# Half stages of a sort on TensorE, replay order, a row sum on ScalarE, and GpSimd in a neighbour softmax

## The chip, the cores and the metric

One Trainium2 chip; the program runs on one core. The metric is the device time of one execution, in microseconds (us).

## The reference

The input x has 1,024 maps (16 x 64) of 128 x 128 numbers. Two layers follow one another.

- Layer 0, "trend attention": each row of a map is normalised (LayerNorm), its mean is taken off again, and for all pairs of rows n, m of one map `score = -(q2[n] + k2[m] - 2*qk[n,m])` is computed, minus the squared distance of the rows. The 128 x 128 scores of a map are ranked against each other, the weight is `-log(rank/n)` divided by its row sum, and the weighted rows pass two linear maps and are added to x.
- After it comes a token recurrence: LayerNorm, a matrix, a batch norm over all tokens, then `y = sigmoid(wx[t] + y @ V.T)` along 8,192 tokens (64 maps of 128 rows) for 16 images at once.
- Layer 1: a 3 x 3 neighbour attention per pixel: `logits = q * (k_tap + emb_tap)` for nine taps, softmax over the taps, a sum weighted by the values v. A second recurrence like the first ends the program.

All arithmetic is float32.

## The kernel before

The program `program` (L1732) runs its parts one after the other.

**Distances, sort, replay, mixing.** 128 maps are one batch, one map per partition; there are 8 batches. `ranks` (L798) treats one batch. Distances are symmetric, so a map has 8,192 keys (`SLOTS`) per partition. They are sorted by a network of 91 stages `(p, k)` (`network`, L74): p doubles from 1 to 4096, and within a pass k falls from p to 1. Each stage is done in two halves h = 0, 1 of the keys; `halves` (L678) lists the 181 half stages, with n compared pairs each (1,024 to 2,048). While p is under 4096 the halves are independent; in the last pass (p = 4096, stages 78 to 90) they overlap, and `needed` (L695) makes each half of a stage wait for both of the stage ahead. A half stage is a mask (which pairs are to be swapped, L954, VectorE), the minima (L958) and the maxima (L959), written to the other key buffer. Where `by_tensor` (L707) says so, the mask is made otherwise: TensorE subtracts in chunks of at most 512 pairs (two products with the identity and its negative, L907 and L908, into one of four PSUM banks), and ScalarE turns each chunk into the mask with a Relu (L1044). ScalarE also copies the keys that a stage leaves out (L1033). Minima and maxima of the next stage wait until TensorE has read the keys that they overwrite (`diffed`), and until the copies of the stage ahead are there (`passed`). Each mask is stored to DRAM by SP from a ring of eight.

The **replay** ("unsort", L963 to L986) runs the stages backwards on the int16 places, to give each key its rank. SP brings each mask back (L855), ScalarE copies the lower element of each pair away (`kept`, L1056), VectorE does two predicated copies (L979, L982). VectorE takes both halves of a stage together: the L979 of both, then the L982 of both. Halves come in the order 1, 0 (the list reversed). `unsort_needed` (L700) says after which earlier half a half may start: in the last pass half 0 needs only half 0 and half 1 needs both.

**What is put beside it.** Work of other batches is put at fixed places of these lists (slots; slot 181 is the first of the replay) by `beside`. The distances of the next batch (`Distances`, L300; 8 pairs of rounds of 8 maps, a pair each `DIST_EVERY` = 20 slots from slot 4) run beside the sort: row statistics (VectorE, `moments`), GpSimd's power, normalising (ScalarE, L377), a second set of row statistics of the normalised rows (`second_mean`, L359, VectorE: 8 BATCH_NORM_STATS and 7 small instructions), centring (L386), transposes (L414), three evictions (L394 to L396), products (L424, L427), and `finish` (L398), which adds the row's squared norm and stores to `dist_tile` in eight instructions of 128 x 128. The mixing of the batch before (`Mixing`, L490; 16 pairs of rounds) runs beside the replay: pair i starts at slot `MIX_FIRST + MIX_EVERY * i` = 190 + 9i, its loads are issued by SP, ScalarE's `widen` (L541) waits for them one slot later, `values` (L550) comes three slots later and waits for VectorE's `scales` (L601), and so on until `finish` (L603) nine slots later. With the first pair SP also loads the keys of the next batch (L486). The first batch's distances (`first_distances`, L431) and the last mixing (`last_mixing`, L618) have nothing beside them. `restart` (L1709) clears the sort's semaphores after each batch. Batches 1 to 6 are the body of one loop.

**Recurrences.** `scan` (L1197) is a chain over 8,192 steps: a product with V (L1377, TensorE) and a sigmoid (L1410, ScalarE), 32 steps in a chunk; `over_all` (L1215) peels the first and last four chunks and loops over the rest, four chunks (128 steps) in a body, on every engine.

**Neighbour attention.** `neighbours` (L1441) works through 128 tiles of 8 rows x 128 pixels on 128 channels (1,024 numbers per partition). VectorE's body for tile n: `weigh(n-1)` (L1612: nine taps times the values, three instructions of 3,072), `logits(n)` (L1624: nine instructions of 1,024, from `k_tile` in SBUF and q in PSUM; then the maximum over the taps in four instructions, L1632; then the maximum is subtracted in three instructions of 3,072, L1636), `finish(n-1)` (L1643 to L1654: the division and the residual). ScalarE: `guess(n-1)` (log and exp of the sum of the exponentials, with two table loads), `copies(n+1)` (k and v out of PSUM, L1561), `exps(n)` (three of 3,072, L1568). TensorE: `sums(n-1)` (L1536: the nine exponentials added in PSUM, 18 products of 512 columns, then the nine weighted values, 18 more), `products(n+1)` (L1520, L1524: k, v, q). GpSimd does nothing here. `logits(n)` waits for all of the products of its tile.

```python
def by_tensor(p, k, h):
    return h == 1 and k >= 64                                        # L709
...
pe.matmul(diff, c.ident[:, :], lo, start=True, stop=False)           # L907
pe.matmul(diff, c.minus_ident[:, :], hi, start=False, stop=True)     # L908
...
for part in range(3):                                                # L1634
    e = slice(3 * part, 3 * part + 3)
    dve.tensor_tensor(taps[:, e, :], taps[:, e, :],
                      c.tap_max[:, :].unsqueeze(1).to_broadcast([P, 3, PIXELS]), ALU.subtract)
```

Of the kernel before, what the change touches and what calls it, by code (L numbers as in the profile page):

```python
# [299 lines left out]
class Distances:  # L300


    def __init__(self, c, x, batch):
        self.c, self.s, self.x, self.batch = c, c.dist_sems, x, batch
        self.out = as_rows(c.dist_band)
        self.rows = (c.norm, c.norm_odd)
        self.first, self.second, self.third = GROUP + 5, 3, GROUP + 7
        self.steps = self.first + self.second + self.third
        self.pairs_before = batch * (ROUNDS // 2)
# [49 lines left out]
    def second_mean(self, dve, i, u):  # L359
# [11 lines left out]
    def normalise(self, act, i, u):  # L371
# [26 lines left out]
    def finish(self, act, i, u):  # L398
        c, s = self.c, self.s
        act.wait_ge(s["dist_out"][u], (self.pairs_before + i + 1) * 32)  # L400
        for h in range(2):
            act.wait_ge(s["gram"], self.round(i, u) * 2 + h + 1)
            for j in range(HALF):
                m = HALF * h + j
                act.activation(c.dist_tile[u][:, m, :], c.bank[2 + h][:, j * N:(j + 1) * N], ACT.Identity,
                               bias=c.q_norm[u][:, m:m + 1]).then_inc(s["dist_done"], 1)
# [287 lines left out]

def needed(before, p, h):  # L695
# [11 lines left out]
def by_tensor(p, k, h):  # L707

    return h == 1 and k >= 64  # L709
# [79 lines left out]
MIX_FIRST, MIX_EVERY = 190, 9  # L789
# [8 lines left out]
def ranks(nc, c, batch, mix, dist):  # L798
# [8 lines left out]
    places = c.places[:, :].rearrange("q (n i) -> q n i", i=BAND)  # L807
    uses = [len(range(r, total, RING)) for r in range(RING)]
# [7 lines left out]
    with nc.Block() as block:  # L816

        @block.sync
        def _(sp):
# [30 lines left out]
            for j in range(total):  # L850
                i = total - 1 - j
# [69 lines left out]
        def _(dve):  # L921
# [44 lines left out]
            while j < total:  # L966

                stage, both = work[total - 1 - j][0], []
                while j < total and work[total - 1 - j][0] == stage:
                    _, p, k, h, n = work[total - 1 - j]  # L970
# [19 lines left out]
        def _(act):  # L990
# [57 lines left out]
            for j in range(total):  # L1048
                _, p, k, h, n = work[total - 1 - j]
# [10 lines left out]
def unsort_schedule():  # L1060

    work = halves()[::-1]
# [134 lines left out]
def scan(nc, c, src, dst, normed, layer):  # L1197
# [32 lines left out]
    with nc.Block() as block:  # L1230
# [173 lines left out]
        def _(act):  # L1404
            def body(act, d, q, n, first, last):
                u = q % 2
                for k in range(STEPS_IN):
                    e = columns(k)
                    act.wait_ge(s["pre_ready"], n * STEPS_IN + k + 1)
                    act.activation(c.scan_y[u][:, e], c.bank[u][:, e], ACT.Sigmoid).then_inc(s["y_ready"], 1)  # L1410

            over_all(act, body)
# [4 lines left out]
TAPS = 9  # L1417
CHANNELS = 8
# [22 lines left out]
def neighbours(nc, c, normed, x2, x3):  # L1441
# [12 lines left out]
    steps_front, steps_back = TAPS + 4, 3 + 4  # L1454

# [11 lines left out]
    with nc.Block() as block:  # L1467
# [45 lines left out]
        def _(pe):  # L1513
            def products(n, u, arrived):

                tile = c.normed_tile[u]
                pe.wait_ge(s["conv_in"][u], arrived)
                for i, (kind, r0, rows) in enumerate(pieces):
                    pe.wait_ge(s["kv_copied"], n * len(pieces) + i + 1)
                    pe.matmul(c.bank[4 + i % 2][:, 0:rows * L], c.conv_w[:, kind, :], tile[:, r0:r0 + rows, :],  # L1520
                              start=True, stop=True).then_inc(s["kv"], 1)
                pe.wait_ge(s["logits_done"], n + 1)
                for h in range(2):
                    last = pe.matmul(c.bank[h][:, :], c.conv_w[:, 0, :], tile[:, 1 + 4 * h:5 + 4 * h, :], start=True, stop=True)  # L1524
                last.then_inc(s["kqv_done"], 1)

            def sums(n, u):
                pe.wait_ge(s["exp_done"], 3 * n + 3)
# [350 lines left out]
```

## Time and profile before

| | us |
|---|---|
| median of 3 runs (35239.48 to 35247.85) | 35245.89 |
| the profiled execution's own time | 35259.09 |
| its span, first to last instruction | 35257.0 |
| busy: TensorE / VectorE / ScalarE / GpSimd | 21785.3 / 24255.3 / 11877.0 / 1835.5 |
| sort and replay, 8 batches, from the first L942 to the last L982 | 359 to 17,069 |
| recurrence of layer 0 | 17,822 to 23,300 |
| neighbour attention | 23,300 to 29,500 |
| recurrence of layer 1 | 29,776 to 35,251 |

The span is one profiled execution; all durations of the prediction are its. It took 13.2 us more than the median. "Idle before" is the time in which an engine had nothing to do ahead of an instruction, with what ended it; "issue" is a wait for which the profile shows no releaser.

### The profile page before, as it was taken

Reading aid. Unit: us, or ns where it says so; the run is one execution under the profiler, and the core shown is the slowest. Engines: PE = TensorE matmul, PEld = TensorE weight load, DVE = VectorE, ACT = ScalarE, POOL = GpSimd, SP = SyncE. Lnnn points to the kernel's source line nnn. Section 1 sums busy time; section 2 is a strip of 40 time slices with the busy share of each in tenths; the row PEclk is TensorE's granted clock in tenths of the full one; section 3 lists DMA queues with packets and bytes.
Section 4 is the critical chain, followed back from the end, with each engine's and each line's share of the span. In section 5 each row is a group of like instructions: output and inputs, shape, how many; then the busy total and the mean of one; then the engine's idle time right before and its main releaser. Section 6 shows DMA issues by size and latency. Waiting matters only on the chain. (4 is left out here: it accounts for less than half of the span.)

```text
span 35257.0 us, 348615 instructions
## 1 busy us (share of the span) xinstructions
PE 21785.3 (62%) x102284; PEld 12633.7 (36%) x103692; DVE 24255.3 (69%) x30856; ACT 11877.0 (34%) x30288; POOL 1835.5 (5%) x1687
## 2 busy tenths in 40 slices
PE   2202323233242332413599999988888887999999
PEld 1101212112121221302456666643333335666665
DVE  6999898988979889798543333369999996111111
ACT  3333433334333333423542222233333335222222
POOL 0000000000000000000210000000000002000000
PEclk6656666565665656656799999999999999999999
DMA  3233333334233332323421111111111113000000
GB/s 94 101 101 103 107 94 114 94 104 104 96 115 92 106 101 100 114 82 108 111 60 37 37 37 37 37 37 37 37 35 37 37 37 90 24 24 24 25 25 24
DMA packets 1991036, 2447.16 MB, mean 69 GB/s; under 512 B 616273, under 2 KB 1405777, under 8 KB 1990481
## 3 DMA queue, kind: packets, MB, share of 16 engines
q1 hardware_dynamic: 1987984, 2441.01, 23.6%
q8 instruction: 194, 3.18, 0.0%
q14 instruction: 362, 2.96, 0.0%
q10 hardware_dynamic: 2496, 0.01, 0.0%
HBM read 1309.23 MB, written 1131.44 MB: 69 GB/s over the span
## 5 line engine op out<-in xcount | busy, mean ns | idle before, releaser
L1358 PE MATMUL psum<-idle_work 128*128 128x384 bf16 (+2 forms) x23240 | 6573.5, 330 | 90.3 <-issue 0.2
L1377 PE MATMUL psum<-scan_y,rnn_vt 128*128 128x16 f32 x32764 | 6472.4, 273 | 0.0
L1377 PEld LDWEIGHTS psum<-scan_y,rnn_vt 128*128 128x128 f32 x32764 | 4870.9, 188 | 4371.3 <-ACT scan_y L1410 3847.7
L1410 ACT ACTIVATE scan_y<-psum 128x16 f32<-128x16 f32 x16384 | 2998.3, 183 | 7982.8 <-PE psum L1377 7982.8
L1284 DVE COPY scan_cols<-psum 128x512 f32<-128x512 f32 x512 | 354.1, 692 | 6761.8 <-PE psum L1334 6761.8
L979 DVE COPY_PREDICATED places<-mask,places 128x2048 int16<-128x2048 int16 (+11 forms) x1448 | 3085.8, 2161 | 1461.9 <-issue 907.3
L1056 ACT ACTIVATE kept<-places 128x2048 int16<-128x2048 int16 (+11 forms) x1448 | 2454.2, 1708 | 3201.7 <-DVE places L982 3201.7
L907 PE MATMUL psum<-keys,ident 128*128 128x512 f32 (+3 forms) x1616 | 949.1, 673 | 3512.2 <-DVE keys L959 3512.2
L982 DVE COPY_PREDICATED places<-mask,kept 128x2048 int16<-128x2048 int16 (+11 forms) x1448 | 3033.5, 2145 | 0.3
L958 DVE TENSOR_TENSOR keys<-keys 128x2048 f32<-128x2048 f32 (+10 forms) x1432 | 2947.4, 2058 | 30.9 <-PE psum L908 24.4
L959 DVE TENSOR_TENSOR keys<-keys 128x2048 f32<-128x2048 f32 (+10 forms) x1432 | 2946.0, 2057 | 0.0
L1536 PE MATMUL psum<-taps,ident 128*128 128x512 f32 x4608 | 2316.3, 667 | 874.3 <-ACT taps L1568 869.3
L414 PE MATMUL psum<-ident,q_tile 128*128 128x128 f32 x1024 | 167.6, 318 | 4189.0 <-ACT q_tile L386 4189.0
L1358 PEld LDWEIGHTS psum<-idle_work 128*128 128x128 bf16 x24648 | 2660.2, 131 | 4.9 <-issue 1.1
L954 DVE TENSOR_TENSOR mask<-keys 128x2048 bf16<-128x2048 f32 (+11 forms) x1224 | 2537.6, 2074 | 53.8 <-DVE batch_norm L354 14.6
L1033 ACT ACTIVATE keys<-keys 128x1024 f32<-128x1024 f32 (+10 forms) x2288 | 1002.1, 495 | 4299.7 <-DVE keys L959 4291.9
L570 PE MATMUL psum<-rank_tile,ident 128*128 128x512 f32 x512 | 380.8, 835 | 3065.0 <-ACT rank_tile L541 2923.3
L1536 PE MATMUL psum<-weighted,ident 128*128 128x512 f32 x4608 | 1998.4, 592 | 0.0
L293 POOL TENSOR_TENSOR norm_rstd<-norm_var_eps,minus_half 128x4 f32<-128x4 f32 (+1 forms) x706 | 830.5, 1176 | 18484.3 <-DVEq L1154 6239.0
L1536 PEld LDWEIGHTS psum<-taps,ident 128*128 128x128 f32 x4608 | 982.3, 217 | 2209.1 <-issue 1726.5
L907 PEld LDWEIGHTS psum<-keys,ident 128*128 128x128 f32 x1616 | 338.2, 222 | 3922.2 <-DVE keys L959 3233.4
L414 PEld LDWEIGHTS psum<-ident,q_tile 128*128 128x128 f32 x1024 | 141.4, 165 | 4221.0 <-ACT q_tile L386 4082.9
(193 smaller groups left out, 33096.5 us busy)
## 6 DMA issues: line engine op xcount, KB each, us to landing
swap_masks<-mask SPq DMA_DIRECT2D x304, 512.0 KB, 2.6
mask<-swap_masks SPq DMA_DIRECT2D x304, 512.0 KB, 3.3
scan_x<-x_mixed SPq DMA_DIRECT2D x512, 256.0 KB
normed_tile<-normed SPq DMA_DIRECT2D x128, 640.0 KB, 6.3
swap_masks<-mask SPq DMA_DIRECT2D x152, 448.0 KB, 2.5
mask<-swap_masks SPq DMA_DIRECT2D x152, 448.0 KB, 3.3
x_tile<-in_x_dram SPq DMA_DIRECT2D x128, 512.0 KB, 5.2
dist_band<-dist_tile SPq DMA_DIRECT2D x128, 512.0 KB, 4.0
```

What stands on the lines that cost most here:

```text
L907: pe.matmul(diff, c.ident[:, :], lo, start=True, stop=False)
L954: own.did(dve.tensor_tensor(packed(c.mask[r], lo), lo, hi, ALU.is_gt))
L958: own.did(dve.tensor_tensor(lower, lo, hi, ALU.min))
L959: own.did(dve.tensor_tensor(upper, lo, hi, ALU.max))
L979: own.did(dve.copy_predicated(lo, mask, hi))
L982: n = own.did(dve.copy_predicated(hi, mask, kept))
L1033: act.activation(to, kept, ACT.Copy).then_inc(s["passed"], 1)
L1056: act.activation(packed(c.kept[j % 2], lo), lo, ACT.Copy).then_inc(s["kept"], 1)
L1358: pe.matmul(c.bank[7][:, 0:columns], c.idle_work[:, 0:P], c.idle_work[:, 0:columns], start=True, stop=True)
L1377: pe.matmul(c.bank[u][:, columns(k)], vt, y, start=False, stop=True, skip_group_check=True).then_inc(s["pre_ready"], 1)
L1410: act.activation(c.scan_y[u][:, e], c.bank[u][:, e], ACT.Sigmoid).then_inc(s["y_ready"], 1)
L1536: last = pe.matmul(c.bank[bank + h][:, :], c.ident[:, :], tile[:, j, e], start=(j == 0), stop=(j == TAPS - 1))
```

## The change

1. `by_tensor` also takes k = 16 and 32 of half 1, and k >= 512 of half 0: 54 half stages of a batch instead of 28 (94,192 pairs instead of 49,088; 193 chunks instead of 101).
2. The replay takes half 0 of a stage ahead of half 1 (`replay`); the mixing pairs start at slot 204 and every 8 slots.
3. `second_mean` no longer computes statistics: ScalarE's normalising instructions write each row's sum (`accum_out`), and VectorE only scales it. The squared norm of the row comes from four more products per half (`q_sq` against ones) in the same PSUM group, and `finish` copies each bank with one instruction.
4. ScalarE's program for a recurrence is one loop over pairs of chunks (64 steps in a body, 128 turns), without peeled chunks.
5. Neighbour attention: VectorE does logits(n), weigh(n-1), the maxima and the subtraction of five taps, finish(n-1); GpSimd subtracts the maximum of the other four taps, one instruction of 1,024 each, once logits of the next tile has begun; ScalarE exponentiates those four singly; TensorE's order is keys, the sum of exponentials in two parts (5 taps, 4 taps), queries, the sum of values, values; `logits` waits for the queries and keys only.
6. `retire` clears the semaphores of the first part once.

```diff
-        self.first, self.second, self.third = GROUP + 5, 3, GROUP + 7
+        self.first, self.second, self.third = GROUP + 5, 3, 1
...
-        row_moments(dve, own, c.q_tile[u], GROUP, t, 0.0)
         dve.wait_ge(s["dist_done"], self.round(i, u) * GROUP + GROUP)
-        own.did(dve.tensor_scalar(c.q_norm[u][:, :], t.var_eps[:, :], float(L), None, ALU.mult))
-        n = own.did(dve.tensor_scalar(t.mean[:, :], t.mean_sum[:, :], -0.5, None, ALU.mult))
+        n = own.did(dve.tensor_scalar(t.mean[:, :], c.q_sum[u][:, :], -1.0 / L, None, ALU.mult))
...
-                                  scale=t.rstd[:, j:j + 1]).then_inc(s["q_normed"], 1)
+                                  scale=t.rstd[:, j:j + 1], accum_out=c.q_sum[u][:, j:j + 1]).then_inc(s["q_normed"], 1)
...
-                act.activation(c.dist_tile[u][:, m, :], c.bank[2 + h][:, j * N:(j + 1) * N], ACT.Identity,
-                               bias=c.q_norm[u][:, m:m + 1]).then_inc(s["dist_done"], 1)
+            act.activation(c.dist_tile[u][:, HALF * h:HALF * (h + 1), :], c.bank[2 + h][:, :].rearrange("p (j n) -> p j n", n=N),
+                           ACT.Copy).then_inc(s["dist_done"], HALF)
...
+                pe.matmul(c.bank[2 + h][:, e], c.q_sq[h][:, e], c.ones[:, :], start=False, stop=False)
...
+def replay(work):
+    return [work.index(w) for w in sorted(work, key=lambda w: (-w[0], w[3]))]
...
-    return h == 1 and k >= 64
+    return k >= 16 if h == 1 else k >= 512
...
-MIX_FIRST, MIX_EVERY = 190, 9
+MIX_FIRST, MIX_EVERY = 204, 8
...
-            over_all(act, body)
+            with act.Fori(0, total // 2) as i:
+                for u in range(2):
+                    for k in range(STEPS_IN):
...
+BY_POOL = 5
+EXPS = 2 + TAPS - BY_POOL
...
             def body(pe, i, n, odd=0):
+                if not final:
+                    keys(n + 1, 1 - odd, 16 if first else (i + 2) * 16)
+                if not first:
+                    sum_exps(n - 1, 1 - odd)
+                if not final:
+                    queries(n + 1, 1 - odd)
+                if not first:
+                    sum_values(n - 1)
+                if not final:
+                    values(n + 1, 1 - odd)
...
+            def below_max(n, u):
+                pool.wait_ge(s["logits_begun"], n + 2)
+                for j in range(BY_POOL, TAPS):
+                    pool.tensor_tensor(c.taps[u][:, j, :], c.taps[u][:, j, :], c.tap_max[:, :], ALU.subtract).then_inc(s["pool_shifted"], 1)
...
             def body(act, i, n, odd=0):
+                if not final:
+                    copies(n + 1, 1 - odd, 1)
+                if not first:
+                    exps_of_pool(n - 1, 1 - odd)
                     guess(n - 1)
                 exps(n, odd)
+                if not final:
+                    copies(n + 1, 1 - odd, 2)
...
+                logits(n, odd, own, n)
                 weigh(n - 1, 1 - odd, own)
-                logits(n, odd, own, n)
+                shift(n, odd, own, n * (TAPS - BY_POOL))
                 finish(i, n - 1, 1 - odd, own)
```

## Rows read from the trace of the kernel before

**Rows 1.** The profile page, part 1: each engine's busy time and share.

```profile
PE 21785.3 (62%) x102284; PEld 12633.7 (36%) x103692; DVE 24255.3 (69%) x30856; ACT 11877.0 (34%) x30288; POOL 1835.5 (5%) x1687
```

**Rows 2.** Stretches: us; busy PE, PEld, DVE, ACT, POOL (instructions); TensorE's clock, DMA, GB/s.

```profile
4414.40:5534.80 1120.40, 286.96 (x852) 152.61 (x852) 1092.80 (x1008) 350.56 (x870) 33.14 (x17) 0.62 0.30 96
5534.80:6527.20 992.40, 377.53 (x1472) 273.82 (x1472) 791.70 (x554) 408.64 (x404) 40.52 (x32) 0.60 0.37 112
23300.00:29500.00 6200.00, 5224.03 (x11996) 2304.76 (x11997) 5826.40 (x3628) 2144.78 (x2037) 87.58 (x96) 0.91 0.12 39
```

**Rows 3.** Timeline of VectorE in the sort of batch 2, around one second_mean.

```profile
4504.90 2.29 DVE L959 TENSOR_TENSOR keys<-keys 128x2048 f32<-128x2048 f32 x1
4507.10 1.64 DVE L258 BATCH_NORM_STATS2 norm_odd_stats<-q_tile 128x6 f32<-128x128 f32 x8
...
4510.04 1.23 DVE L954 TENSOR_TENSOR mask<-keys 128x1024 bf16<-128x1024 f32 x1 [0.25 <-DVE norm_odd_mean L366]
4511.18 1.22 DVE L958 TENSOR_TENSOR keys<-keys 128x1024 f32<-128x1024 f32 x1
```

**Rows 4.** Timeline of TensorE, then VectorE, at the start of the last pass (stages 78 to 80).

```profile
5389.94 2.08 PE L907 MATMUL psum<-keys,ident 128*128 128x512 f32 x2 [11.52 <-DVE keys L959]
...
5393.51 1.04 PE L907 MATMUL psum<-keys,ident 128*128 128x512 f32 x2
...
5398.68 1.02 PE L424 MATMUL psum<-q_squared,ones 128*128 128x512 f32 x2
...
5402.19 1.02 PE L907 MATMUL psum<-keys,ident 128*128 128x512 f32 x2
...
5409.26 1.23 DVE L958 TENSOR_TENSOR keys<-keys 128x1024 f32<-128x1024 f32 x1 [2.45 <-PE psum L908]
```

**Rows 5.** Replay: what ended VectorE's waits before L979 in batch 2; timeline rows.

```profile
  issue: 133.6, 29
...
1487.36 4.89 DVE L979 COPY_PREDICATED places<-mask,places 128x2048 int16<-128x2048 int16 x2 [2.03 <-ACT kept L1056]
...
5937.58 3.43 DVE L979 COPY_PREDICATED places<-mask,places 128x1536 int16<-128x1536 int16 x2 [5.16 <-issue]
...
5948.73 2.36 DVE L979 COPY_PREDICATED places<-mask,places 128x1024 int16<-128x1024 int16 x2 [4.23 <-issue]
...
5982.10 2.53 DVE L979 COPY_PREDICATED places<-mask,places 128x2040 int16<-128x2040 int16 x1 [4.59 <-issue]
```

**Rows 6.** Timeline of one tile of the neighbour attention: VectorE, and TensorE's sum of values.

```profile
25002.10 10.81 DVE L1624 SCALAR_TENSOR_TENSOR taps<-k_tile,emb,psum 128x1024 f32<-128x1024 f32 x9 [0.52 <-DVE weighted L1612]
25013.06 3.36 DVE L1632 TENSOR_TENSOR max_of_rows<-taps 128x3072 f32<-128x3072 f32 x1
25022.36 9.89 DVE L1636 TENSOR_TENSOR taps<-taps,tap_max 128x3072 f32<-128x3072 f32 x3
25039.21 9.89 DVE L1612 TENSOR_TENSOR weighted<-taps,v_tile 128x3072 f32<-128x3072 f32 x3 [1.85 <-ACT taps L1568]
25049.62 10.82 DVE L1624 SCALAR_TENSOR_TENSOR taps<-k_tile,emb,psum 128x1024 f32<-128x1024 f32 x9 [0.51 <-DVE weighted L1612]
...
25061.58 15.61 PE L1536 MATMUL psum<-weighted,ident 128*128 128x512 f32 x36
```

**Rows 7.** GpSimd's two-input instructions by line (ns min/median/max); then VectorE's timeline beside one.

```profile
L534 POOL TENSOR_TENSOR q_t_doubled<-x_tile,mlp_const x256: 1262/1266/1275, 3476.7 to 17371.1; 128x512 f32<-128x512 f32 x128
...
L1108 POOL TENSOR_TENSOR norm_shift<-norm_rstd,norm_mean x128: 201/201/203, 17399.9 to 29744.2; 128x8 f32<-128x8 f32 x128
...
17226.65 1.13 DVE L612 SCALAR_TENSOR_TENSOR dist_tile<-psum,inv_sum,q_t_doubled 128x128 f32<-128x128 f32 x4
17226.67 2.52 POOL L534 TENSOR_TENSOR q_t_doubled<-x_tile,mlp_const 128x512 f32<-128x512 f32 x2 [13.39 <-DVE dist_tile L612]
```

**Rows 8.** What ended ScalarE's waits before L1410, then VectorE's before L942.

```profile
  PE psum L1377: 7982.8, 16384
...
  issue: 119.1, 5
```

More of the change, by code:

```diff
@@ L966, in _ @@
             while j < total:
-                stage, both = work[total - 1 - j][0], []
-                while j < total and work[total - 1 - j][0] == stage:
-                    _, p, k, h, n = work[total - 1 - j]
+                stage, both = work[back[j]][0], []
+                while j < total and work[back[j]][0] == stage:
+                    _, p, k, h, n = work[back[j]]
                     lo, hi = pairs(c.places, p, k, h)
@@ L1060, in unsort_schedule @@
 def unsort_schedule():
-    work = halves()[::-1]
+    work = halves()
+    work = [work[i] for i in replay(work)]
     undone, swapped = [], []
@@ L1513, in _, with keys_or_values @@
         def _(pe):
-            def products(n, u, arrived):
-                tile = c.normed_tile[u]
+            def keys_or_values(n, u, kind):
+                for i, (of, r0, rows) in enumerate(pieces):
+                    if of == kind:
+                        pe.wait_ge(s["kv_copied"], n * len(pieces) + i + 1)
+                        last = pe.matmul(c.bank[4 + i % 2][:, 0:rows * L], c.conv_w[:, kind, :], c.normed_tile[u][:, r0:r0 + rows, :],
+                                         start=True, stop=True).then_inc(s["kv"], 1)
@@ L1517, in products, with keys, queries @@
+            def keys(n, u, arrived):
                 pe.wait_ge(s["conv_in"][u], arrived)
[L1518 to L1521, printed above, removed]
+                keys_or_values(n, u, 1)
+            def queries(n, u):
                 pe.wait_ge(s["logits_done"], n + 1)
@@ new lines, in queries, with values, tap_sum @@
+                last.then_inc(s["q_done"], 1)
+            def values(n, u):
+                keys_or_values(n, u, 2)
+                pe.wait_ge(s["kv"], (n + 1) * len(pieces))
+                pe.sem_inc(s["kqv_done"], 1)
+            def tap_sum(bank, tile, taps):
+                for h in range(2):
+                    e = slice(512 * h, 512 * (h + 1))
+                    for j in taps:
+                        last = pe.matmul(c.bank[bank + h][:, :], c.ident[:, :], tile[:, j, e], start=(j == 0), stop=(j == TAPS - 1))
+                return last
@@ L1539, in body @@
             def body(pe, i, n, odd=0):
                 peeled = isinstance(n, int)
[L1541 to L1546 removed]
+                first, final = peeled and n == 0, peeled and n == total - 1
+                if not final:
+                    keys(n + 1, 1 - odd, 16 if first else (i + 2) * 16)
@@ L1548, in _ @@
+                if not first:
[6 more added lines that the diff above has]
+                    values(n + 1, 1 - odd)
             pe.wait_ge(c.conv_w_in, 16 * 2 * GROUPS * (3 + 3 * 4))
-            products(0, 0, 16)
+            keys(0, 0, 16)
+            queries(0, 0)
+            values(0, 0)
             over_all(pe, body)
-            sums(total - 1, 1)
+            sum_exps(total - 1, 1)
@@ L1719, in _, with retire @@
                 dve.sem_inc(sem, 16)
+def retire(nc, *sems):
+    with nc.Block() as block:
+        @block.vector
+        def _(dve):
+            for sem in sems:
+                dve.sem_clear(sem)
 def credits(nc, *given):
@@ L1809, in program @@
             last_mixing(nc, c, x, x1)
+            retire(nc, *c.keys_in, c.ranks_out,
+                   *(one for part in (dist, sort, mix) for sem in part.values() for one in (sem if isinstance(sem, list) else [sem])))
         for layer, (src, dst, normed) in enumerate(((x1, x2, c.normed), (x3, result, None))):
```

109 lines of the change are left out of this document (60 added, 49 removed).

## The prediction

> **What bounds it now.** I began with the page's busy shares [rows 1]: VectorE leads with 69%, but that is an average over unlike stages, so I cut the span into stretches [rows 2]; the table above has the ends of the recurrences. A sort takes 1,120.4 us with VectorE busy for 1,092.8 of them (97.5%). The replay of the same batch takes 992.4 us with VectorE at 791.7: 200 us are waits, and none of the other engines is busy even half of the time. In the neighbour attention VectorE is busy for 94% and TensorE for 84%. In a recurrence each of the 16,384 waits of ScalarE ends by TensorE's product [rows 8], so a step is a round trip between the two. VectorE's work thus counts in the sort and the attention, waits count in the replay, and in the recurrences neither.
>
> **Masks moved, sort.** 26 more half stages of a batch, 45,104 pairs, lose the mask on VectorE. The pitch of a VectorE instruction is 2.20 us for 2,048 pairs (4504.90 to 4507.10) and 1.14 for 1,024 [rows 3], so 0.08 us and 1.035 ns a pair: 26 x 0.08 + 45,104 x 1.035 ns = 48.8 us, by 8 batches **-390 us**. ScalarE gets 92 more Relus a batch beside some 770 us of idle time [rows 2], which costs nothing as far as they are not late.
>
> **What TensorE then holds up.** The new chunks cost it 1.72 us each at full clock and 3.57 for the first after a pause: the first of four runs from 5389.94 to 5393.51, and the rest end at 5398.68, 5.17 us later [rows 4]. Four chunks are 8.7 us after a pause, 6.9 within a run. For k = 16 and 32 of half 1, VectorE has 11 us a stage (five instructions of 2.20) and needs TensorE's reading done only 6.6 us into the next: covered. For k >= 512 both halves are TensorE's, and VectorE has only minima and maxima. With p under 4096 the halves follow separately and TensorE may start half 0 some 4.4 us early: by adding the chunks up stage by stage, p = 512 and 1024 lose about 1 us, p = 2048 (8, 4 and 6 chunks, 31 us, against 20 of VectorE, then stages with a mask again) about 2, and some 8 more where ScalarE's centring and evictions stand in its queue between Relus, so that copies come late. In the last pass both engines go in step, and each stage costs the longer of the two. Stage 78: TensorE 8.7 + 6.9 = 15.6 against 8.8, wait 6.8. Then TensorE has the products of a distance round in its queue, 3.5 us now (5398.68 to 5402.19), 5.2 with the four more 128-column products a half, and four chunks: 12.1 against 4.4, wait 7.6. Stage 80: transposes 0.9 (estimated as eight of the 128-column instructions) and six chunks 10.3 against 6.7, wait 4.5. Stage 81: 5.2 and seven chunks 12.0 against 7.75 and the next mask 1.9, wait 7.5. Sum 26.4, of which 2.5 are there already [rows 4]. So 34 us in each of 7 batches, and 16 in the last, which has no distances beside it (6.8 + 2.5 + 3.6 + 2.4 and 2, less 1.3): **+254 us**. Bounds: 0 if all were absorbed; 92 chunks x 1.72 x 8 = 1,266 if all of them showed. I take the ladder, since the wait of 2.45 us in the rows is exactly such a step.
>
> **Second statistics gone.** From the end of the key instruction to the next mask is 2.94 us now (4507.10 to 4510.04) [rows 3]; one small instruction, 0.17, and the wait of 0.25 behind it stay: -2.51 us, 16 rounds in 7 sorts, **-281 us**. The 8 row sums of ScalarE may cost nothing, or at most as much again as a small ACTIVATE each (0.2 us, estimated from the small ones of this trace); in the sort ScalarE has time. The first batch's distances have no cover: there VectorE's part was waiting for ScalarE anyhow, ScalarE gains in finish and loses by the sums and four products: **+15 us** (0 to 35). `retire` clears some 60 semaphores once: **+5**.
>
> **Replay.** In the last pass VectorE waits 2.03 us at each stage for ScalarE's copy of half 1, which needs both halves of the stage before [rows 5]. Half 0 first, the copy of half 0 starts while half 1 is being written, and that of half 1 while VectorE does half 0. Ten such waits go (k = 1 to 512); those around k = 2048, where one half is empty, stay: -21 us a batch. But the mixing pairs make most of the waits of batches 1 to 7. A pair that starts on the first half of a stage costs 5.16 us for its loads (ScalarE's widen and then the copies behind it in the queue) and 4.23 to 5 for `values` [rows 5]; one that starts on a second half costs about 8 (4.59, then some 2.7 and two small ones) [rows 5], since one more instruction lies over each wait. At every 9 slots these alternate; from slot 204 every 8, all 16 start on a first half: +18 us for 7 batches, in place of -21. That leaves about -3.5 there, and -21 in batch 0: **-46 us**. Bounds: -170 if the parity costs nothing, +180 if each pair costs 2 us more. SP's loads of keys move with the first pair and stall it by some 25 us as before.
>
> **Neighbour attention.** The period is 47.52 us (25002.10 to 25049.62): logits 10.96, maxima 9.30, subtraction 9.82, finish 5.18, the wait for the exponentials 1.85, weigh 10.41 with its wait [rows 6]. Now VectorE subtracts five of nine taps, 5.5 us, and the 1.85 goes: the two exponentials it needs first have been made in the period before. 10.96 + 10.41 + 9.30 + 5.5 + 5.18 + 0.25 for a wait more = 41.6. Is anything else late? GpSimd's instruction of 512 takes 1.27 us and one of 8 takes 0.20 [rows 7], so 1,024 take 2.34, four 9.4, from the start of logits, which last 10.96; above, twice 1.27 each is 10.2, still under it. ScalarE ends its four about 11 us in; weigh needs the last at 18. TensorE: first five exponentials at 0.3 to 9 us, four more 11.1 to 18 (15.6 us a sum of 36 instructions [rows 6]), queries to 19.8, the sum of values after weigh 21.4 to 37, where finish needs it at 38.6; values and keys to 42. It has 1.6 us of slack at either place. 5.9 us x 127 tiles = **-749 us**.
>
> First the row: VectorE's L612, whose inputs are one in PSUM and one in SBUF, runs 1.13 us for four beside GpSimd's L534, and neither is longer than alone [rows 7]. Logits have the same kinds of inputs. The Trainium skill ("SBUF — State Buffer", Who interferes with whom) says that a VectorE instruction with two SBUF inputs and a GpSimd instruction that reads SBUF shut each other out for a whole instruction, one with one SBUF input does not. By that rule the overlap with logits is free and an overrun into weigh would cost its length; by the row alone the sum is the same.
>
> **ScalarE's loop.** The sigmoids wait for TensorE every time [rows 8], also at the old loop's edges: **0**.
>
> **Sum.** -390 + 254 - 281 + 15 + 5 - 46 - 749 = -1,192 us. On the profiled execution's 35,259 us that gives 34,067; it stands 13 us above the median, so **34,054 us**.
>
> **Rivals.** (a) TensorE's queue costs twice as much, 500 us: its clock is half after pauses, and late Relus delay the copies of the next stage. For it: TensorE's clock is 0.62 on average in the sort [rows 2]. 34,300 us. (b) Attention is bound by TensorE: 1.6 us of slack is small beside 36.9 us of products; a slow first chunk after each pause and the k and v copies could make a period 44.5: +2.9 x 127, 34,420 us. Against it: the pauses would be about 2 us, now they are 7. (c) The lag in the last passes is absorbed, or mixing pairs cost less: 33,880 us. (d) **Slower**: GpSimd's subtractions stop VectorE each time, place: logits. Four of 2.54 us make a period 51.8 instead of 41.6: +1,290, 35,350 us. It decides from 2.35 us per subtraction. Against it speak [rows 7]. (e) **Slower**: the edges of ScalarE's loop. VectorE waits 23.8 us (119.1 / 5) where the long batch loop turns [rows 8]; 256 turns instead of 124 on ScalarE would be +3,100 us at that price, 37,200; it decides from 9 us a turn. Against: the 124 turns of now show no wait that TensorE did not end. Beside it, the Trainium skill ("Runtime: NRT & Kernel Launch", Instruction fetch mechanics) says that a taken branch out of the window of fetched instructions makes the engine wait; by it a shorter body would rather gain nothing or help.
>
> **Chances.** Forecast 0.60; (a) 0.13; (b) 0.10; (c) 0.12; (d) 0.04; (e) 0.01. A measurement of this kernel tells about 0.2%, 70 us, from no change: faster 0.94, same 0.01, slower 0.05. The range takes in (a), (b) and (c) with the bounds of the terms: 33,750 to 34,480 us.
>
> **What would show it.** A period of 41.6 us in the attention, with GpSimd's four instructions of about 2.35 us inside VectorE's logits and L1536's second part starting about 11 us in; 153 - 26 = 127 masks (L954) a batch; VectorE waiting for TensorE's L908 at stages 79 to 82 by about 7, 8, 4 and 7 us; no 2.03 us waits up to k = 512 in the last pass of the replay; mixing waits of 5 us in pairs; recurrences as long as now. Wrong if the sort stays above 1,080 us (I expect about 1,065), the replay above 1,000, or the period above 43.

## The result, and the profile after

The changed kernel took 34,668.65 us (median of 4, 34,596.43 to 34,739.76) against 35,246.65 for the kernel before: ratio 0.9836, 95% interval 0.9816 to 0.9857. It is faster by 578 us, where 1,192 had been forecast, and lies above the range (33,750 to 34,480). Its runs also scatter more (0.4%) than those of before (0.02%). The profiled execution took 34,675.66 us with a span of 34,673.9.

First the page's busy shares, which answer to [rows 1], and stretches of a sort, the replay behind it and the attention, which answer to [rows 2] (columns as there).

```profile
PE 23235.9 (67%) x107276; PEld 13541.5 (39%) x108684; DVE 22999.1 (66%) x28728; ACT 12644.4 (36%) x31918; POOL 3043.8 (9%) x2199
```

```profile
4302.20:5369.70 1067.50, 466.62 (x1476) 250.72 (x1476) 1006.37 (x758) 391.69 (x994) 33.16 (x17) 0.72 0.32 100
5369.70:6349.00 979.30, 377.93 (x1472) 273.83 (x1472) 789.64 (x554) 409.24 (x404) 40.55 (x32) 0.60 0.37 113
23300.00:28000.00 4700.00, 4257.60 (x9842) 1823.62 (x9841) 4500.09 (x2460) 1822.01 (x1786) 1044.33 (x447) 1.00 0.12 41
```

The sort is 53 us shorter with VectorE 86 us less busy; the replay is 13 us shorter with the same work. From such marks the span divides as follows; all numbers are of the two profiled executions. A sort counts from its first L945 (L942 before) to the replay's first copy, a recurrence from its first to its last sigmoid, the attention from tile to tile over 127 periods.

| part | before | after | difference |
|---|---|---|---|
| up to the first sort | 359.3 | 386.6 | +27 |
| 8 sorts | 8870.1 | 8459.8 | -410 |
| 8 replays | 7709.7 | 7608.5 | -101 |
| 127 periods of attention | 5951.5 | 5327.1 | -624 |
| recurrence of layer 0 | 5474.3 | 5780.0 | +306 |
| recurrence of layer 1 | 5474.3 | 5679.5 | +205 |
| all between them | | | +14 |
| span | 35257.0 | 34673.9 | -583 |

So the first four parts moved the way that was forecast, the sorts by the forecast amount, the replays by twice theirs and the attention by 83% of its. The recurrences, where nothing was forecast, lost 511 us. The groups of instructions have the reason, under ScalarE's line of sigmoids (L1414, L1410 before):

```profile
L1414 ACT ACT_TABLE_LOAD x256 | 328.4, 1283 | 72.6 <-issue 55.0 <-PEq L1799 17.6
```

256 table loads: one at the head of each of 128 turns, in both recurrences. The kernel before has the same group with two, one ahead of each recurrence:

```profile
L1410 ACT ACT_TABLE_LOAD x2 | 2.6, 1283 | 17.5 <-PEq L1724 17.5
```

Neither kernel's source names these loads; they are placed automatically. The reading, which kernels 1 to 4 below bear out: with the first chunks peeled off, the loop is entered with the sigmoid's table and needs no load in its body. Without them, the body's first sigmoid can be reached with another table loaded, so the load stays in the body and is made in each turn, though the table is the right one from the second turn on. The Trainium skill ("ScalarE: Activation LUTs", Step-by-step: what each stage is for) says that the compiler puts the load right before the ACTIVATE that needs it, and the row in the timeline below agrees. The same page of the Trainium skill (What ACT_TABLE_LOAD costs) gives 1,283 ns for a load, which this row has too; the drain of some 1.38 us that it adds for a switch to a different set does not show at these reloads, where the next sigmoid starts 1.29 us after the load does. Nor does it show at a real switch: in each of the 128 tiles of the attention the exponential (L1624) starts 1.31 us after the logarithm ahead of its load has ended.

One edge, in the timelines of ScalarE and then TensorE:

```profile
17512.36 0.18 ACT L1414 ACTIVATE scan_y<-psum 128x16 f32<-128x16 f32 x1 [0.48 <-PE psum L1381]
17512.77 1.28 ACT L1414 ACT_TABLE_LOAD   x1 [0.23 <-issue]
17514.06 0.18 ACT L1414 ACTIVATE scan_y<-psum 128x16 f32<-128x16 f32 x1
```

```profile
17511.50 0.54 PE L1362 MATMUL psum<-idle_work 128*128 128x512 bf16 x2
...
17513.05 0.32 PE L1362 MATMUL psum<-idle_work 128*128 128x384 bf16 x1
17514.30 0.40 PE L1381 MATMUL psum<-scan_y,rnn_vt 128*128 128x16 f32 x2 [0.92 <-ACT scan_y L1414]
...
17515.21 0.73 PE L1362 MATMUL psum<-idle_work 128*128 128x512 bf16 x2
...
17516.96 0.91 PE L1362 MATMUL psum<-idle_work 128*128 128x512 bf16 x2
```

The step over the edge takes 1.70 us in place of 0.668, and TensorE stands idle for 0.92 of them. (TensorE's filler products, `idle_work`, have no result that is used; both kernels have them.) Behind this edge two fillers of 512 columns stretch from 0.54 us to 0.73 and then 0.91. The stretches beside it tell why: the granted clock (the column before the DMA share) goes from 1.00, 2.4 GHz, to 0.50, 1.2 GHz.

```profile
17512.20:17514.20 2.00, 1.11 (x8) 0.61 (x8) 0.72 (x5) 1.60 (x3) 1.01 (x1) 1.00 0.46 82
17514.20:17516.20 2.00, 1.90 (x11) 1.29 (x12) 0.95 (x4) 0.41 (x3) 0.00 (x0) 0.81 0.42 160
17516.20:17518.20 2.00, 2.00 (x11) 1.36 (x10) 0.00 (x0) 0.42 (x3) 0.00 (x0) 0.50 0.01 3
```

At half clock a step takes mostly 0.88 to 1.07 us, and eleven steps in the median are late behind such an edge. In the first recurrence 127 edges cost 132 us, and 615 late steps behind 54 of these edges cost 174. The clock's record has 54 stretches at 1.2 GHz there, 570 us together, and each of the 615 late steps lies in one or across its end. In the second recurrence an edge takes 1.68 us, and 309 late steps behind 50 edges cost 76. So the edges cost nearly the same in both and the late steps do not; that these make the runs scatter is likely but not shown, since only one execution of a kernel has a trace.

### The profile page after: what moved, and what is told of

It reads as the page before. It is cut to its first block and busy times, and to the rows that moved or that the text cites. A ratio compares the mean times of both kernels' runs of the same rounds, so it can differ in the third digit from the quotient of the medians.

```text
span 34673.9 us, 360799 instructions
## 1 busy us (share of the span) xinstructions
PE 23235.9 (67%) x107276; PEld 13541.5 (39%) x108684; DVE 22999.1 (66%) x28728; ACT 12644.4 (36%) x31918; POOL 3043.8 (9%) x2199
## 3 DMA queue, kind: packets, MB, share of 16 engines
q1 hardware_dynamic: 1987984, 2441.01, 23.8%
## 5 line engine op out<-in xcount | busy, mean ns | idle before, releaser
L1381 PEld LDWEIGHTS psum<-scan_y,rnn_vt 128*128 128x128 f32 x32764 | 5095.6, 194 | 4615.4 <-ACT scan_y L1414 4100.0
L1362 PE MATMUL psum<-idle_work 128*128 128x384 bf16 (+2 forms) x23240 | 6809.9, 341 | 99.3 <-issue 12.7
L1414 ACT ACTIVATE scan_y<-psum 128x16 f32<-128x16 f32 x16384 | 3015.1, 184 | 8096.0 <-PE psum L1381 8093.2
L910 PE MATMUL psum<-keys,ident 128*128 128x512 f32 (+5 forms) x3088 | 1670.1, 624 | 2895.5 <-DVE keys L962 2895.3
L957 DVE TENSOR_TENSOR mask<-keys 128x2048 bf16<-128x2048 f32 (+11 forms) x1016 | 2133.4, 2100 | 56.6 <-DVE batch_norm L354 14.3
L1546 PE MATMUL psum<-taps,ident 128*128 128x512 f32 x4608 | 2040.5, 597 | 138.2 <-ACT taps L1617 134.5
L910 PEld LDWEIGHTS psum<-keys,ident 128*128 128x128 f32 x3088 | 605.9, 205 | 3642.9 <-DVE keys L962 2779.0
L1047 ACT ACTIVATE mask<-psum 128x512 bf16<-128x512 f32 (+4 forms) x1544 | 870.6, 580 | 2064.5 <-PE psum L911 2058.2
L911 PE MATMUL psum<-keys,minus_ident 128*128 128x512 f32 (+5 forms) x3088 | 1611.3, 605 | 0.0
```

Source lines behind the costliest of these rows:

```text
L957: own.did(dve.tensor_tensor(packed(c.mask[r], lo), lo, hi, ALU.is_gt))
L1362: pe.matmul(c.bank[7][:, 0:columns], c.idle_work[:, 0:P], c.idle_work[:, 0:columns], start=True, stop=True)
L1381: pe.matmul(c.bank[u][:, columns(k)], vt, y, start=False, stop=True, skip_group_check=True).then_inc(s["pre_ready"], 1)
L1546: last = pe.matmul(c.bank[bank + h][:, :], c.ident[:, :], tile[:, j, e], start=(j == 0), stop=(j == TAPS - 1))
```

## The experiments

All times are medians of 4 runs; the kernel before took 35,247 us beside kernels 1 to 5 and 8 to 10, and 35,256 beside 6, 7, 11 and 12. Kernels 1, 3 and 4 are the changed kernel with one edit, 2 is the kernel before with one edit, 5 and 6 stand on kernel 3, and 7 to 12 on kernel 1. They are numbered here in the order of the argument. The theories of the first four are named in their expectations: T, a table load in each turn; F, instruction fetch at each turn; O, something else of the change.

**1. The old loop back.**

```diff
-            with act.Fori(0, total // 2) as i:
...
+            over_all(act, body)
```

> The changed kernel with the old peeled loop of ScalarE's sigmoids in the recurrences; all other parts of the change stay. Theory T (the automatic table load now lies inside the loop's body and is made 128 times a recurrence, 1.28 us each, and TensorE's granted clock falls behind each gap): both recurrences 5,474 us as before, 34,669 - 511 = 34,158 us (34,100 to 34,220), ratio to before 0.969. Rival F (the turns of a loop cost instruction fetch on ScalarE, 128 of them in place of 62): the same number here. Rival O (something else of the change, such as buffers or semaphores placed elsewhere, slows the recurrences): they stay at 5,680 to 5,780, total 34,670.

34,167.6 us (34,164.8 to 34,174.5), ratio 0.9694 [0.9678, 0.9710]: 501 us came back. Both recurrences take 5474.5 and 5474.3, not one step is late, and the group of table loads is down to two:

```profile
L1414 ACT ACT_TABLE_LOAD x2 | 2.6, 1283 | 17.2 <-PEq L1801 17.2
```

**2. The new loop alone, on the kernel before.** The same edit the other way.

> The kernel before with nothing changed but ScalarE's loop in the recurrences. T and F: each recurrence 5,680 to 5,780, so 35,247 + 511 = 35,758 us (35,600 to 35,830; ratio 1.0145). O: 35,247.

35,722.0 us, ratio 1.0135 [1.0118, 1.0152]: 475 us slower. The recurrences take 5727.1 and 5712.4. Rival O falls with these two runs: nothing else of the change touches the recurrences.

**3. A sigmoid ahead of the new loop.**

```diff
+            act.activation(c.primed[:, :], c.zero_row[:, 0:1], ACT.Sigmoid)
             with act.Fori(0, total // 2) as i:
```

> The changed kernel, its short loop of 128 turns kept, with one sigmoid of one column on a scratch tile ahead of the loop, so that the table is loaded before it. T: no load inside the loop, no late steps, 34,158 us, as with the peeled loop. F: the turns are all still there, 34,669. O: 34,669.

34,171.6 us, within 4 of the peeled loop. All 128 turns are still there and cost nothing; only the load has left the body. This separates T from F, which no peeling could.

**4. Four chunks a turn, the load still inside.**

```diff
-            with act.Fori(0, total // 2) as i:
+            with act.Fori(0, total // CHUNKS) as i:
-                for u in range(2):
+                for q in range(CHUNKS):
...
```

> The changed kernel, the loop with four chunks a turn (64 turns of 128 steps) and the table load still inside. T: half as many loads and half as many late steps: about 255 us less, 34,414 us (34,350 to 34,480). F: 64 turns are as many as before the change (62), so 34,158. O: 34,669.

34,385.3 us: 218 above the peeled loop, against 501 with twice as many loads. F had 34,158. In the first recurrence 63 edges cost 65 us, just half, and the late steps behind 31 of them cost 31. Half the loads thus cost half of the edges' time and less than half of the late steps'.

**5. A stall without a load.** On kernel 3, at the head of each turn:

```diff
+                act.activation(c.stall[:, :, :], c.idle_work[:, :].unsqueeze(1).to_broadcast([P, 2, 512]), ACT.Sigmoid)
```

> As the kernel with one sigmoid ahead of the loop (34,172 us, no load in the loop), but each of the 128 turns begins with a sigmoid of 1,024 columns on a scratch tile, about as long (1.1 to 1.3 us) as the table load was. T2 (the rest of the loss is TensorE's clock, which falls after a pause of about a microsecond whatever ScalarE does in it): both recurrences 5,680 to 5,780 again, with single steps of 0.88 to 1.07 us behind an edge, total 34,600 to 34,720. Rival T3 (the late steps come from the load itself, its transfer or the first sigmoids behind it): only the stalls of about 1.1 us x 254 are paid, 34,450 us, and no late steps behind them.

34,336.1 us. ScalarE's timeline at an edge:

```profile
17428.49 0.18 ACT L1416 ACTIVATE scan_y<-psum 128x16 f32<-128x16 f32 x1 [0.48 <-PE psum L1381]
17428.88 1.06 ACT L1411 ACTIVATE stall<-idle_work 128x1024 bf16<-128x1024 bf16 x1 [0.21 <-issue]
17429.84 0.17 ACT L1416 ACTIVATE scan_y<-psum 128x16 f32<-128x16 f32 x1
```

Steps of 1.33 us at 254 edges, 84 us a recurrence, and not one late step: the granted clock is 1.00 throughout both recurrences. T2 as it was put, that any stall of about a microsecond brings the clock down, is wrong; but this stall was the shorter one, 1.33 against 1.70 at the edge, so T3 was not shown either. T3's 34,450 was missed too, since a stall costs 0.66 us of the step and not 1.1.

**6. The stall made longer.** As 5, with 1,410 columns.

> As the kernel with a sigmoid of 1,024 columns at the head of each turn (34,336 us: steps of 1.33 us at the edges, none late behind them), but with 1,410 columns, so that the step at an edge is about as long as with the table load (1.70 us). If the length of TensorE's pause alone makes its clock fall: late steps of 0.88 to 1.07 us return, recurrences 5,680 to 5,780, total 34,590 to 34,720. If the late steps belong to the table load: edges of 1.70 us alone, 5,605 each, 34,430 us.

34,488.3 us; the edges are 1.65 us. ScalarE behind one of them, and the granted clock beside it:

```profile
17839.61 1.38 ACT L1411 ACTIVATE stall<-idle_work 128x1410 bf16<-128x1410 bf16 x1 [0.19 <-issue]
...
17843.55 0.18 ACT L1416 ACTIVATE scan_y<-psum 128x16 f32<-128x16 f32 x1 [0.48 <-PE psum L1381]
17844.43 0.18 ACT L1416 ACTIVATE scan_y<-psum 128x16 f32<-128x16 f32 x1 [0.70 <-PE psum L1381]
```

```profile
17841.00:17843.00 2.00, 1.89 (x12) 1.10 (x12) 0.60 (x3) 0.55 (x4) 0.00 (x0) 1.00 0.45 169
17843.00:17845.00 2.00, 2.00 (x11) 1.31 (x11) 0.00 (x0) 0.43 (x3) 0.00 (x0) 0.66 0.02 6
17845.00:17847.00 2.00, 2.00 (x12) 1.43 (x11) 0.00 (x0) 0.37 (x2) 0.00 (x0) 0.50 0.00 0
```

The late steps and the half clock come without any table load: a pause is enough. But in each recurrence they stand behind 8 of 127 edges, not 54 and 50, and cost some 25 us; the recurrences are 5,618 and 5,617, and the time lies between the two that were expected. TensorE's idle time at an edge, read at one of each, is 0.55 us in kernel 5, 0.85 here and 0.92 with the load. Whether these last hundredths of the pause make the difference or the load adds something stays open.

**7. Masks as before the change.** On kernel 1:

```diff
-    return k >= 16 if h == 1 else k >= 512
+    return h == 1 and k >= 64
```

> The changed kernel with the peeled sigmoids (34,168 us), with TensorE's half stages as before (half 1, k >= 64): the masks' part of the change undone. By the prediction's terms (-390 of masks, +254 of waits) 34,304 us, a sort of 1,085. Rival (the sort's gain came from the statistics and the products, and the masks gave little net): 34,170 to 34,230. Rival (the waits are smaller than 254): 34,400 or above.

34,336.4 us: the masks' part is worth 169 us (136 forecast). The same batch in both, this kernel first and then kernel 1:

```profile
6430.10:7514.10 1084.00, 307.68 (x1108) 178.35 (x1108) 1054.77 (x784) 344.21 (x902) 33.14 (x17) 0.64 0.31 99
```

```profile
6368.60:7435.80 1067.20, 465.02 (x1476) 250.08 (x1476) 1006.17 (x758) 391.18 (x994) 33.14 (x17) 0.72 0.32 100
```

VectorE's busy time falls by 48.6 us, the sort by 16.8. What lies between is in the waits, kernel 7 first again:

```profile
DVE keys L961 <- PE psum L911: 6.3, 2, 4.7
```

```profile
DVE keys L961 <- PE psum L911: 35.9, 8, 7.7
```

**8. Half 0 by VectorE.** On kernel 1, `return k >= 16 if h == 1 else False`.

> The changed kernel with the peeled sigmoids (34,168 us), and in the sort the masks of half 0 for k >= 512 (9 half stages, 14,336 pairs a batch) back on VectorE. By the prediction's ladder: 15.6 us of masks come back in each of 8 batches (+124) and TensorE's waits of 26 us in 7 batches and 14 in the last go (-196): 34,096 us, a sort of 1,055 to 1,058 in place of 1,067. Rival (the ladder is smaller than thought, as the masks were worth more): +40 to +124, 34,210 to 34,290.

34,148.8 us, 19 less. In batch 0 the waits fall from 36.0 to 8.8 us, and the sort from 1061.3 to 1049.5: -11.8, at the far end of what was expected (-9 to -12). Batch 1 does the same, but batches 2 to 6 are 9 us longer in sum. At the head of each, VectorE's timeline has a stall that kernel 1 lacks:

```profile
6347.67 0.11 DVE L945 MEMSET keys<- 128x64 f32 x1 [23.10 <-issue]
6347.82 2.29 DVE L957 TENSOR_TENSOR mask<-keys 128x2048 bf16<-128x2048 f32 x1
6364.70 2.29 DVE L961 TENSOR_TENSOR keys<-keys 128x2048 f32<-128x2048 f32 x1 [14.59 <-issue]
```

These five (14.2 to 15.0 us each, 73 in all) are just the batches that begin with the turn of the long loop. The instructions are the same up to there, and only the place of the code changed. The trace has transfers of code in this gap, here queue and kind, number and MB of those from 6352 to 6363 us:

```profile
q14 instruction: 3, 0.02, 2.5%
q8 instruction: 1, 0.02, 1.0%
```

In each of the five turns such a group starts 10 to 11 us into the batch, and VectorE goes on 1.7 to 3.9 us after the last of its four transfers has landed; in kernel 1 a like group lands at the same distance from the turn and VectorE does not wait. So the stall fits a fetch of code after the jump. The Trainium skill ("Runtime: NRT & Kernel Launch", Instruction fetch mechanics) says that a taken branch out of the window of fetched code makes the engine wait for a transfer, with which these rows agree. No run moved the code alone. Without the five stalls the expected 34,096 would have been missed by 20 us on the other side.

**9. Old mixing slots.** On kernel 1, `MIX_FIRST, MIX_EVERY = 190, 9`.

> The changed kernel with the peeled sigmoids (34,168 us), and the mixing pairs back at slots 190, 199, ... (every 9) instead of 204, 212, ... The prediction's parity (a pair that starts on a first half costs 10 us, on a second half 8): 7 batches by -18, 34,042 us, a replay of 963 in place of 981. Rival (a pair's cost hangs on the work, not on the slot's parity): within 3 us a batch, 34,150 to 34,190.

34,133.7 us, 34 less, where the parity forecast 126. A replay is 977.4 us in place of 982.

**10. Old order of the replay.** On kernel 1, slots of the change kept:

```diff
-    return [work.index(w) for w in sorted(work, key=lambda w: (-w[0], w[3]))]
+    return list(range(len(work)))[::-1]
```

> The changed kernel with the peeled sigmoids (34,168 us), and the replay in the old order, half 1 first; the mixing slots stay 204, every 8. By the prediction: +21 us in each batch, the ten waits of 2.03 us in the last pass back, 34,168 + 168 = 34,336 us; replay 784 and 1,002. Rival (the order brings its 21 us only where no mixing pairs are, batch 0, since pairs hide the waits): 34,190 to 34,230, replay 784 and 985 to 990.

34,330.2 us, 163 more (168 forecast): a replay of 782.5 us in batch 0, and 1,001.8 in the mean of batches 1 to 6. The order is worth 20 us in batches with pairs as in the one without, so the rival falls. What ended VectorE's waits in the replay of batch 3: here, in kernel 1, and in kernel 9.

```profile
DVE places L982 <- issue: 159.3, 32, 6.2
DVE places L982 <- ACT kept L1059: 55.9, 18, 26.7
```

```profile
DVE places L982 <- issue: 160.0, 32, 6.9
DVE places L982 <- ACT kept L1059: 37.2, 11, 26.8
```

```profile
DVE places L982 <- issue: 127.7, 27, 6.7
DVE places L982 <- ACT kept L1059: 62.3, 33, 27.1
```

The order takes seven waits for `kept` away. The slots shift waits between the two kinds; their sum goes from 197.2 to 190.0, not by 18.

**11. Five taps by GpSimd.** On kernel 1, `BY_POOL = 4`.

> The changed kernel with the peeled sigmoids (34,168 us), and BY_POOL 4 in place of 5: in the attention GpSimd subtracts five taps and VectorE four. If VectorE's instructions alone set the period and GpSimd does not disturb them: one tap less, -1.09 us a tile x 126 = -137, 34,031 us, period 40.9. GpSimd's five are 11.7 us from the start of logits, which last 10.82, so the fifth overlaps weigh's first product. By the Trainium skill's rule (SBUF — State Buffer, Who interferes with whom) those two, both with two inputs in SBUF, shut each other out: 0.6 us of the 1.09 is lost, 34,105 us. Rival (TensorE is near its bound and the fifth exponential comes later): period 42 or more, 34,168 or above.

34,474.8 us, 307 more: the rival. The mean period is 44.24 us (5618.4 / 127). VectorE, then TensorE, in one tile:

```profile
25027.05 10.26 DVE L1669 TENSOR_TENSOR weighted<-taps,v_tile 128x3072 f32<-128x3072 f32 x3 [0.33 <-DVE taps L1682]
...
25056.52 1.22 DVE L1712 TENSOR_TENSOR quotient<-quotient,psum 128x1024 f32<-128x1024 f32 x1 [2.70 <-PE psum L1548]
```

```profile
25017.62 7.03 PE L1548 MATMUL psum<-taps,ident 128*128 128x512 f32 x16
25028.69 10.55 PE L1548 MATMUL psum<-taps,ident 128*128 128x512 f32 x20 [4.04 <-ACT taps L1619]
...
25040.79 15.61 PE L1548 MATMUL psum<-weighted,ident 128*128 128x512 f32 x36
```

TensorE stands 4.04 us for the last exponential of GpSimd's taps, then has 20 products to make instead of 16, and the sum of the values starts at 25040.79, 3.5 us after weigh has ended (25037.31); VectorE waits 2.70 us for it in finish.

**12. Both better choices together.** On kernel 1, the slots of 9 and

```diff
-    return k >= 16 if h == 1 else k >= 512
+    return k >= 16 if h == 1 else k >= 512 and p < SLOTS // 2
```

> The changed kernel with the peeled sigmoids (34,168 us), with two edits: half 0 stays on VectorE in the last pass (p = 4096) alone, and the mixing pairs are back at 190, every 9. By the ladder and the run with all of half 0 on VectorE: 5.0 us of masks come back in 8 batches (+40), TensorE's waits of 24 us in 7 batches and 14 in the last go (-182); mixing slots -34: 33,992 us, a sort of 1,048. Rival (the earlier waits, at p = 2048, are the larger part): 34,060 to 34,130. Where the code's new place brings a stall of 14.6 us with no releaser at the head of five batches, as in that run, it is 73 us more.

34,059.75 us (34,056.2 to 34,062.7), ratio 0.9660 [0.9644, 0.9676], the best of all and 609 under the change as it was made. The sort of batch 0 is 15.1 us shorter, of 19 expected; those of batches 2 to 6 some 10 (1,056.6 against 1,066.5 in the mean), since each of them has a stall of 4.5 to 5.6 us without a releaser a few instructions in, again behind transfers of code. The expected 33,992 was missed by 68 us, and the rival's 34,060 to 34,130 begins where the time lies. These stalls are 25 of it. Another 30 are waits for TensorE: they fell by 152 us over the eight sorts, not by 182, so the rival holds in part: of the 15 us of waits that stay in batch 2, 6.7 are at p = 2048.

## Why the prediction was wrong, point by point

**The step that failed** is "ScalarE's loop: 0". The row it rested on [rows 8] was right: each sigmoid waited for TensorE, also at the edges of the old loop. But that loop had its first turns peeled off, and the change removed them. An edge without a table load says nothing of one with it. A row that could have raised the question was there and was not read: table loads under L1410, x2. Kernels 1 to 4 show the cause: a table load at the head of each of 256 turns, and TensorE's half clock behind some of them. None of the signs of being wrong that the prediction named would have caught it: the sort (1,067), the replay (979) and the period (41.95) all stayed on the right side. Rival (e) had the right place, but the wrong mechanism and price (23.8 us a turn, deciding from 9): the turn costs nothing, the load about 2.0 us (511 / 254) with what follows it.

**Without it** the change gives 34,168 us, inside the range and 114 above the forecast. Part of this closeness is luck: in the profiled spans the attention missed by +124 us and the replays by -44, the way up to the first sort by +8, and +15 lie between the parts. By its terms:

- **Masks, -390.** 48.6 us a batch measured, 48.8 forecast.
- **TensorE's waits, +254.** 29.6 us more in the waits of batch 3, and some 2 in small ones, of 34. The ladder's four steps in the last pass, 6.8, 7.6, 4.5 and 7.5, were 6.9, 7.7, 4.4 and 7.3 in the changed kernel (batch 2, below). The 11 us ahead of that pass came out in size and not in kind. Some 8 of them had been put down to ScalarE's late copies, and VectorE waits 1.4 for these. TensorE's differences at p = 2048 cost 6.7 (1.3, 2.0 and 3.4, at k = 256, 128 and 64) where 2 had been forecast. Another 3.4 come at p = 128, k = 16 of half 1, which had been called covered: TensorE has the products of a distance round (L420 to L424, 4649.72 to 4656.7) in its queue ahead of the differences. Kernel 8 has this wait too, kernel 7 has not. Net of masks the eight sorts gained 161 us (kernel 7 to kernel 1: 8610.8 to 8449.7).

```profile
4662.29 2.02 DVE L961 TENSOR_TENSOR keys<-keys 128x1792 f32<-128x1792 f32 x1 [3.44 <-PE psum L911]
...
5226.27 2.29 DVE L961 TENSOR_TENSOR keys<-keys 128x2048 f32<-128x2048 f32 x1 [6.86 <-PE psum L911]
...
5238.43 1.23 DVE L961 TENSOR_TENSOR keys<-keys 128x1024 f32<-128x1024 f32 x1 [7.66 <-PE psum L911]
...
5249.60 1.76 DVE L961 TENSOR_TENSOR keys<-keys 128x1536 f32<-128x1536 f32 x1 [4.41 <-PE psum L911]
...
5266.81 2.03 DVE L961 TENSOR_TENSOR keys<-keys 128x1792 f32<-128x1792 f32 x1 [7.31 <-PE psum L911]
```

- **Second statistics, -281.** The sorts of kernel 7 stand 259 under those of before (8610.8 against 8870.1), 37 us a batch, of 40. These two kernels differ in the four more products and the shorter `finish` too, so this is the price of the part as a whole.
- **First distances, +15 (0 to 35).** +27. ScalarE's sums are instructions of their own: `ACTIVATION_READ_ACCUMULATOR`, 0.19 us, 512 for each of two tiles. The text had bounded them by that price and put them at nothing where ScalarE has time. The first batch has 128 of them, 24 us, with nothing to hide behind; that they are the reason was not tested.
- **Replay, -46.** -101. (By its own terms, 8 x 21 against 7 x 18, the forecast was -42.) The order is right (8 x 21 forecast, 163 measured, 155 of them in the replays); the parity was mis-sized: 18 us a batch forecast; in the old order 9 (before to kernel 10: replays 7709.7 to 7775.4, +66), in the new one 5 (kernel 9 to kernel 1). Two us for a pair that starts on a first half were read from single pairs and did not hold for all of them.
- **Neighbour attention, -749.** -624, and the mechanism as forecast: GpSimd inside logits, no wait for exponentials.

```profile
25020.97 10.82 DVE L1680 SCALAR_TENSOR_TENSOR taps<-k_tile,emb,psum 128x1024 f32<-128x1024 f32 x9 [0.88 <-DVE conv_out L1715]
25032.12 9.89 DVE L1667 TENSOR_TENSOR weighted<-taps,v_tile 128x3072 f32<-128x3072 f32 x3 [0.33 <-DVE taps L1680]
...
25051.64 5.56 DVE L1696 TENSOR_TENSOR taps<-taps,tap_max 128x3072 f32<-128x3072 f32 x2
...
25020.96 9.34 POOL L1588 TENSOR_TENSOR taps<-taps,tap_max 128x1024 f32<-128x1024 f32 x4 [32.85 <-DVEq L1677]
```

  GpSimd's four take 9.34 us (9.4 forecast), logits 10.82 as alone, so rival (d) is out. The size was lost in the reading of before: the tile of [rows 6] had a period of 47.52, the longest of a pattern whose mean is 46.86 (5951.5 / 127), 84 us; the new mean is 41.95 and not 41.6, 44 more.

Rival (a), a queue of 500 us, and rival (b), TensorE as the bound of the attention, did not come true, though kernel 11 shows how near (b) was: one tap more on GpSimd is enough.

## What to carry to other kernels

A loop that is no longer peeled is not the same loop: what its first turn did once, a table load above all, can move into the body and be paid in each turn, so count the table loads of a line before and after, or put one call of the function ahead of the loop (34,172 us in kernel 3, against 34,669). A price for a loop over many periods is its length divided by their number; a single period, read where the timeline happened to be opened, was 1.4% off and cost 84 us of the forecast. Work given to an engine beside the critical one has to be followed to the last of its consumers: with the fifth tap GpSimd still ended 0.5 us into weigh, and it was TensorE, behind ScalarE, that came late.

## What the runs showed of the hardware

- A pause of TensorE in a chain that otherwise holds 2.4 GHz can cost more than itself. With edges of 1.33 us the steps behind all 254 stayed at 0.668; with 1.65 us they were late, at 1.2 GHz, behind 8 of the first 127, with the table load (1.70) behind 54.
- The turn of a loop on ScalarE cost nothing that a step of 0.668 us could show, in 128 turns of kernel 3; VectorE's long loop has 22.4 to 26.1 us at each turn in all kernels, and in kernels 8 and 12 a second stall of 14.2 to 15.0 or 4.5 to 5.6 us a few instructions later.
- In kernel 11 GpSimd's fifth subtraction ended about 0.5 us into VectorE's first product of weigh (25015.89 + 11.66 against 25027.05), both with two inputs in SBUF. The three products of that weigh:

```profile
L1669 DVE TENSOR_TENSOR weighted<-taps,v_tile x3: 3346/3347/3718, 25027.1 to 25034.0; 128x3072 f32<-128x3072 f32 x3
```

  The first of them took 3,718 ns, 0.37 us more than the others; in nearly all tiles of kernel 11 it is 3.67 to 3.76 us. The changed kernel has a stronger case in its last tile, where no logits follow and weigh runs beside GpSimd from the start:

```profile
28508.67 10.85 DVE L1667 TENSOR_TENSOR weighted<-taps,v_tile 128x3072 f32<-128x3072 f32 x2 [0.36 <-DVE conv_out L1715]
...
28508.54 15.47 POOL L1588 TENSOR_TENSOR taps<-taps,tap_max 128x1024 f32<-128x1024 f32 x4 [32.08 <-DVEq L1740]
```

  Two products take 5.43 and 5.49 us in place of 3.35, and GpSimd's four subtractions 15.47 in place of 9.34. Logits, with one input in PSUM, ran beside GpSimd at their old length (10.82 us). The Trainium skill ("SBUF — State Buffer", Who interferes with whom) has the rule that a VectorE instruction with two inputs in SBUF and a GpSimd instruction that reads SBUF shut each other out, and one with a single SBUF input does not; all of these rows agree with it.
